# Layer 0 of a two-layer graph network: score, mask and sort operands read from PSUM, the leaky ReLU as a maximum of two exponentials, seven row buffers

## What was changed

In layer 0 the pair scores `z` lie in PSUM, two banks of their own. ScalarE takes two exponentials of them, of z/5 - 2 into SBUF (`low`) and of z - 2 in place; VectorE takes the larger of the two and the lower clip in one instruction on PSUM and SBUF, and the shares are a plain minimum of that and the mask. `bend` comes one set later in VectorE's order, and `pairs` waits for the shares of two sets before, since the scores stay in one buffer. The window's numbers, which the mask is made with, are copied to PSUM once. In the sorts of chunks 1 to 3 ScalarE copies the upper halves of the keys to PSUM ahead of each compare step, and VectorE reads the lower halves from SBUF and the upper ones from PSUM. The row and score-window buffers go from four to seven; the staging of the projection moves into the row buffers, and small PSUM buffers are merged. Outside this layer, semaphores of the two fallback functions are merged, and those are not executed with these inputs.

```diff
@@ -47,7 +47,7 @@
 UNIT = 4
 COPIES = 4
 WIN0 = 80
-SLOTS = 4
+SLOTS = 7
 CHUNKS = 4
 CHUNK_TILES = TILES // CHUNKS
 CHUNK_SETS = CHUNK_TILES // UNIT
@@ -246,28 +246,32 @@
         spread, widest, widest_row = one("spread", [P, CHUNKS + 1, 2]), one("widest", [P, 2]), one("widest_row", [1, 2])
         line = one("line", [P, 2])
         ends, ends1_i = one("ends", [P, 2, 4]), one("ends1_i", [P, 4], I32)
-        w_in_sb = one("w_in_sb", [P, D])
         den, rden, std, rstd, shift = (one(n, [P, NB]) for n in ("den", "rden", "std", "rstd", "shift"))
         stats, mv = one("stats", [P, NB, 6]), one("mv", [P, NB, 2])
         off = one("off", [P, TILES])
         base_row = one("base_row", [1, SETS], I32)
         rows_all = one("rows_all", [P, SLOTS, UNIT, HW])
-        work = one("work", [P, 8, UNIT * WIN0])
+        masks_all, lows_all = one("masks_all", [P, 2, UNIT * WIN0]), one("lows_all", [P, 2, UNIT * WIN0])
         shares_uw = one("shares_uw", [P, (2 * UNIT + SLOTS) * WIN0])
         kw, kT, att_sb = one("kw", [P, D + 2]), one("kT", [P, D]), one("att_sb", [P, 2])
-        ones = one("ones", [P, P])
-        ps_agg = psum("ps_agg", [P, 2, 2, 512])
+        ones, w_in_sb = one("ones", [P, P]), kT
+        ps_agg, ps_z = psum("ps_agg", [P, 2, 512]), psum("ps_z", [P, 2, 512])
         ps_sort = psum("ps_sort", [P, COLS])
-        ps_base, ps_small = psum("ps_base", [P, 512]), psum("ps_small", [P, 512])
+        ps_base, ps_win = psum("ps_base", [P, 512]), psum("ps_win", [P, 512])
         base_d = nc.dram_tensor("at_base_d", [SETS], I32, kind="Internal")
         rows = [rows_all[:, j] for j in range(SLOTS)]
         share = [shares_uw[:, q * UNIT * WIN0:(q + 1) * UNIT * WIN0].rearrange("p (t x) -> p t x", t=UNIT) for q in range(2)]
         uw = [shares_uw[:, (2 * UNIT + j) * WIN0:(2 * UNIT + j + 1) * WIN0] for j in range(SLOTS)]
         u_out = shares_uw[0:1, 0:NB * P]
-        z, bent, grown, mask = ([work[:, 2 * k + q, :].rearrange("p (t x) -> p t x", t=UNIT) for q in range(2)] for k in range(4))
-        rows_flat, work_flat = rows_all[:].rearrange("p j t x -> p (j t x)"), work[:].rearrange("p k x -> p (k x)")
+        z, mask, low = ([t[:, q, 0:UNIT * WIN0].rearrange("p (t x) -> p t x", t=UNIT) for q in range(2)]
+                        for t in (ps_z, masks_all, lows_all))
+        sums_of = [ps_agg[:, q, 0:2 * WIN0].rearrange("p (k x) -> p k x", k=2) for q in range(2)]
+        win_no = ps_win[:, 0:WIN0]
+        uppers = ps_sort[:, 0:COLS // 2]
+        rows_flat = rows_all[:].rearrange("p j t x -> p (j t x)")
         xt = [rows_flat[:, q * NB * P:(q + 1) * NB * P] for q in range(2)]
-        hv_rows = [work_flat[:, q * NB * HW:(q + 1) * NB * HW].rearrange("p (b x) -> p b x", x=HW) for q in range(2)]
+        hv_rows = [rows_flat[:, 2 * NB * P + q * NB * HW:2 * NB * P + (q + 1) * NB * HW].rearrange("p (b x) -> p b x", x=HW)
+                   for q in range(2)]
         step_low, step_high = keys[1][:, 0:STEPS], keys[1][:, STEPS:2 * STEPS]
         base_all = keys[1][:, 0:STEPS].bitcast(I32)
         x_step, y_step, x1_step = (t.rearrange("p (b x) -> p b x", x=P) for t in (
...
@@ -314,6 +319,17 @@
 
             v = t[:].rearrange("p (n h x) -> p n h x", h=2, x=dist)
             return v[:, :, 0, :], v[:, :, 1, :]
+
+        HALVES = sum(kind in ("flip", "half") for kind, *_ in PLAN)
+
+        def upper(t, size):
+
+            return t[:].rearrange("p (n x) -> p n x", x=size)[:, :, size // 2:size]
+
+        def lifted_upper(dist, turned):
+
+            v = uppers.rearrange("p (n x) -> p n x", x=dist)
+            return v[:, :, dist - 1::-1] if turned and dist > 1 else v
 
         def mirrored(t, size):
@@ -401,7 +417,7 @@
         def _(dve):
             def sort(k):
 
-                first = k * SORT_STEPS
+                first, moved = k * SORT_STEPS, (k - 1) * HALVES
                 for kind, arg, step, turns, where in PLAN:
                     a, b = keys[where], keys[1 - where]
                     a_i, b_i = a[:].bitcast(I32), b[:].bitcast(I32)
@@ -425,12 +441,20 @@
 
                         (a0, a1), (b0, b1) = mirrored(a, arg), mirrored(b, arg)
                         dve.wait_ge(sorting, first + step)
+                        if k:
+                            moved += 1
+                            dve.wait_ge(lifted, moved)
+                            a1 = lifted_upper(arg // 2, True)
                         nc.vector.tensor_tensor(b0, a0, a1, ALU.min)
                         nc.vector.tensor_tensor(b1, a0, a1, ALU.max).then_inc(sorting, 1)
                     elif kind == "half":
 
                         (a0, a1), (b0, b1) = halves(a, arg), halves(b, arg)
                         dve.wait_ge(sorting, first + step)
+                        if k:
+                            moved += 1
+                            dve.wait_ge(lifted, moved)
+                            a1 = lifted_upper(arg, False)
                         nc.vector.tensor_tensor(b0, a0, a1, ALU.min)
                         nc.vector.tensor_tensor(b1, a0, a1, ALU.max).then_inc(sorting, 1)
                     elif kind == "to_columns":
@@ -491,9 +515,8 @@
             def bend(n):
 
                 q = n % 2
-                dve.wait_ge(z_ready, n + 1)
-                reached(dve, grown_ready, n - 1)
-                nc.vector.scalar_tensor_tensor(out=bent[q], in0=z[q], scalar=0.2, in1=z[q], op0=ALU.mult,
+                dve.wait_ge(grown_ready, n + 1)
+                nc.vector.scalar_tensor_tensor(out=z[q], in0=z[q], scalar=LOWEST, in1=low[q], op0=ALU.max,
                                                op1=ALU.max).then_inc(bent_ready, 1)
 
             def masks(n):
@@ -501,18 +524,17 @@
                 q = n % 2
                 dve.wait_ge(offsets_ready, n // CHUNK_SETS + 1)
                 reached(dve, share_ready, n - 1)
-                nc.vector.tensor_tensor(mask[q], c["win_no"][:].unsqueeze(1).to_broadcast([P, UNIT, WIN0]),
+                nc.vector.tensor_tensor(mask[q], win_no.unsqueeze(1).to_broadcast([P, UNIT, WIN0]),
                                         off[:, set_tiles(n)].unsqueeze(2).to_broadcast([P, UNIT, WIN0]),
                                         ALU.is_equal).then_inc(mask_ready, 1)
 
             def shares(n):
 
                 q = n % 2
-                dve.wait_ge(grown_ready, n + 1)
+                dve.wait_ge(bent_ready, n + 1)
                 dve.wait_ge(mask_ready, n + 1)
                 reached(dve, summed, n - 1)
-                nc.vector.scalar_tensor_tensor(out=share[q], in0=grown[q], scalar=LOWEST, in1=mask[q], op0=ALU.max,
-                                               op1=ALU.min).then_inc(share_ready, 1)
+                nc.vector.tensor_tensor(share[q], z[q], mask[q], ALU.min).then_inc(share_ready, 1)
 
             def add(n):
@@ -520,7 +542,7 @@
                 dve.wait_ge(summed, n + 1)
                 reached(dve, added, n)
                 window = acc[:, :, bass.ds(base, WIN0)]
-                nc.vector.tensor_tensor(window, window, ps_agg[:, n % 2, :, 0:WIN0], ALU.add).then_inc(added, 1)
+                nc.vector.tensor_tensor(window, window, sums_of[n % 2], ALU.add).then_inc(added, 1)
 
             def number():
...
@@ -631,19 +653,22 @@
             nc.vector.tensor_tensor(sign_row[:], sign[:, 0:LOG_P], sign[:, 1:LOG_P + 1], ALU.mult).then_inc(signs_ready, 1)
             dve.wait_ge(signs_ready, 3)
             dve.wait_ge(ka_ready, 1)
-            nc.vector.tensor_copy(kw[:, D:D + 2], ps_small[:, 0:2]).then_inc(kw_ready, 1)
+            nc.vector.tensor_copy(kw[:, D:D + 2], ps_base[:, 0:2]).then_inc(kw_ready, 1)
             for _ in sort(0):
                 pass
             for q in range(2):
                 dve.wait_ge(hv_stored[q], 16 * FILLS)
             dve.wait_ge(u_stored, 16 * NODE_STEPS)
+            nc.vector.tensor_copy(win_no, c["win_no"][:]).then_inc(signs_ready, 1)
+            dve.wait_ge(signs_ready, 4)
             dve.wait_ge(pool_set, 3)
             dve.wait_ge(base_moved, 32)
             late, step = number(), iter(())
             for k in range(CHUNKS):
                 turn = sort(k + 1) if k + 1 < CHUNKS else late
                 for n in range(k * CHUNK_SETS, (k + 1) * CHUNK_SETS):
-                    bend(n)
+                    if n >= 1:
+                        bend(n - 1)
                     masks(n)
                     if n >= 1:
                         shares(n - 1)
@@ -655,6 +680,7 @@
                     if n in update_at:
                         step = update(update_at[n])
                     next(step, None)
+            bend(SETS - 1)
             shares(SETS - 1)
             add(SETS - 2)
             add(SETS - 1)
...
@@ -716,9 +742,9 @@
                 pe.wait_ge(share_ready, n + 1)
                 reached(pe, added, n - 1)
                 for t in range(UNIT):
```

(73 more changed lines are left out.)

## The program it belongs to

```python
h = node_states @ kernel
e_feat = jnp.concatenate([h[src], h[dst]], axis=-1)
logits = jax.nn.leaky_relu((e_feat @ kernel_attention)[:, 0], negative_slope=0.2)
scores = jnp.exp(jnp.clip(logits, -2.0, 2.0))
denom = jax.ops.segment_sum(scores, src, num_segments=n_nodes)
alpha = scores / denom[src]
out = jax.ops.segment_sum(h[dst] * alpha[:, None], src, num_segments=n_nodes)
...
x = _layernorm(x + _L0_gnn_ref(x, edge_index_t, L0_gnn_kernel, L0_gnn_kernel_attention), axis=-1)
x = _layernorm(x + _L1_gnn_ref(x, edge_index, edge_weight, edge_attr_50, ...), axis=-1)
```

## Where the time went without the edit

| | |
|---|---|
| median of three executions | 8886.43 us (8884.58 to 8888.67) |
| the profiled execution | 8885.63 us, span 8883.9 us |
| layer 0 gathers (first and last start) | 268.0 to 4662.8 us |
| PE busy | 6433.8 us (72%) |
| POOL busy | 6398.1 us (72%) |
| DVE busy | 3670.6 us (41%) |
| ACT busy | 2013.1 us (23%) |

### Profiler output for the unedited kernel

The page is one execution under the profiler, slowest core; times in us unless marked ns, Lnnn a source line. Parts: engine busy times, 40 slices in busy tenths (PEclk is TensorE's granted clock), DMA queues, the critical chain, the costliest instruction groups (busy, mean ns, idle before and its releaser), DMA issues. The chain is left out here.

```text
span 8883.9 us, 118001 instructions
## 1 busy us (share of the span) xinstructions
PE 6433.8 (72%) x32272; PEld 5425.0 (61%) x32272; DVE 3670.6 (41%) x10458; ACT 2013.1 (23%) x5246; POOL 6398.1 (72%) x6503
## 2 busy tenths in 40 slices
PE   3567676676666667777776778877778777788776
PEld 1466666666666666666765556655656565566564
DVE  8554444544355444333333333333333333333334
ACT  1222222222222223333331111111111111111112
POOL 1677777777777777766765777777777777777774
PEclk7555555555555555555557888888888888888887
DMA  3232233323223223233332222222222222222223
GB/s 90 46 58 59 59 59 57 59 59 58 59 57 59 58 59 61 65 71 74 73 69 72 79 79 79 78 79 79 79 78 79 78 80 78 79 78 79 78 80 94
DMA packets 463591, 624.36 MB, mean 70 GB/s; under 512 B 229122, under 2 KB 305544, under 8 KB 462742
## 3 DMA queue, kind: packets, MB, share of 16 engines
q0 software_dynamic: 206848, 429.00, 21.1%
q1 hardware_dynamic: 218074, 172.14, 8.0%
q10 hardware_dynamic: 38332, 19.47, 0.8%
HBM read 594.22 MB, written 25.90 MB: 70 GB/s over the span
## 5 line engine op out<-in xcount | busy, mean ns | idle before, releaser
L396 POOL DMA_INDIRECT at_rows_all<-hv,dst_i x3232 | 3284.3, 1016 | 1352.6 <-issue 897.6
L1272 POOL DMA_INDIRECT co_h_src<-h,co_src_i x3232 | 3059.0, 946 | 1044.5 <-issue 950.7
L719 PE MATMUL at_ps_agg<-at_shares_uw,at_rows_all 128*128 128x80 f32 x6464 | 1570.6, 423 | 1307.2 <-DVE at_shares_uw L514 1306.7
L719 PEld LDWEIGHTS at_ps_agg<-at_shares_uw,at_rows_all 128*128 128x128 f32 x6464 | 1411.3, 322 | 1463.7 <-DVE at_shares_uw L514 1448.9
L1328 DVE TENSOR_TENSOR co_msg<-co_ps_f,co_h_src 128x512 f32<-128x512 f32 x808 | 558.7, 691 | 2652.6 <-issue 1511.7
L822 ACT ACTIVATE at_work<-at_shares_uw,at_rows_all 128x80 f32<-128x80 f32 x3232 | 902.6, 350 | 3151.1 <-DMA at_rows_all<-hv,dst_i 2898.0
L1377 PE MATMUL co_ps_agg<-co_share,co_msg 128*128 128x64 f32 x6464 | 972.2, 299 | 859.9 <-DVE co_msg L1328 859.3
L721 PE MATMUL at_ps_agg<-at_shares_uw,at_ones 128*128 128x80 f32 x6464 | 1499.5, 411 | 0.0
L1377 PEld LDWEIGHTS co_ps_agg<-co_share,co_msg 128*128 128x128 f32 x6464 | 884.2, 212 | 968.0 <-DVE co_msg L1328 564.2
L1362 PEld LDWEIGHTS co_ps_f<-co_w_sb,co_hid 128*128 128x128 f32 x6464 | 1190.3, 230 | 423.4 <-issue 361.5
L721 PEld LDWEIGHTS at_ps_agg<-at_shares_uw,at_ones 128*128 128x128 f32 x6464 | 1429.0, 323 | 0.0
(11 more groups left out here) (149 smaller groups left out, 2416.2 us busy)
## 6 DMA issues: line engine op xcount, KB each, us to landing
co_at<-in_attr SPq DMA_DIRECT2D x404, 256.0 KB
at_rows_all<-hv,dst_i POOLq DMA_INDIRECT x3232
co_h_src<-h,co_src_i POOLq DMA_INDIRECT x3232
at_shares_uw<-u_d SPq DMA_DIRECT2D x808, 40.0 KB, 2.9
hv<-at_work ACTq DMA_DIRECT2D x14, 458.5 KB, 5.6
at_rows_all<-in_xT SPq DMA_DIRECT2D x14, 448.0 KB, 4.6
at_keys<-in_x SPq DMA_DIRECT2D x14, 448.0 KB, 3.8
x<-at_sign_row ACTq DMA_DIRECT2D x14, 448.0 KB, 3.1
```

Of the source, the lines that this page charges most:

```text
L396: pool.indirect_dma_start(rows[j][:, t, :], None, hv[:, :], bass.IndirectOffsetOnAxis(e["dst_i"][:, n * UNIT + t:n * UNIT + t + 1], 0)).th ...
L719: nc.tensor.matmul(ps_agg[:, q, 0, 0:WIN0], rows[j][:, t, 0:D], share[q][:, t, :], start=t == 0, stop=t == UNIT - 1)
L1272: pool.indirect_dma_start(h_src[q][:, t, :], None, h1[:, :], bass.IndirectOffsetOnAxis(src_i[q][:, t:t + 1], 0)).then_inc(gathered[2 * q + ...
```

## Timing with the edit

The edit saved 3.9% of the run time.

| kernel | median | range |
|---|---|---|
| before | 8887.55 us | 8884.58 to 8894.36, 4 executions |
| after | 8540.76 us | 8539.95 to 8543.49, 4 executions |

The ratio after to before is 0.9609 (95% interval 0.9595 to 0.9624): 346.8 us faster. The forecast was 8600 us.

What follows compares the result with a forecast made beforehand. GpSimd's gathers, issued one after another, were taken to bound layer 0. Gains of 211 us in chunks 0 to 2 and 75 us in the last chunk sum to 286 us, so 8600 us, 8 times in 10 between 8535 and 8680.

Steps and rivals of the forecast that it cites:

- What bounds the stage: Layer 0: GpSimd, issuing gathers one after another, bounds it; layer 1 is untouched.
- The main cause: Layer 0: gathers stretch beside compares reading both operands from SBUF; one of 1.39 us lies across two of them.
- the longest gather, 3684 ns: Layer 0: longest gather 3684 ns against layer 1's 1020 ns, at the same median of 944 ns.
- Layer 1's VectorE: Layer 1: VectorE has a like busy share but reads one operand from PSUM in its big multiply.
- Chunks 0 to 2: 211 us: Layer 0, chunks 0 to 2: reaching layer 1's pace gives back 2424 x 0.087 = 211 us.
- Last chunk: 75 us: Layer 0, last chunk: 149 us possible, only half counted, 75 us, because the closer ScalarE-VectorE loop must also carry node updates.
- The loop itself: Layer 0: pairs, two exponentials, bend, mask and shares add up to some 4 us, against 5.0 us for four gathers.
- ScalarE's extra work: Per set: an exponential (0.55 us) and, in sorting chunks, a copy (some 0.6 us); 880 us become about 1,500, off the path.
- The strongest other side: Layer 0: the loop takes over 5.5 us and paces it at 808 x 5.6 us; program near 9010 us; slower 0.05.

## Review

### Why the prediction was right, and where a term was off

The forecast was a gain of 286 us, to 8600 us. The gain was 346.8 us, to 8540.76 us, near the fast end of the stated range of 8535 to 8680. The mechanism was right; 60 of the 61 us between the two lie in one term, the last chunk.

**What bounds the stage (right).** The forecast took GpSimd's gathers as what paces layer 0, one after another, and so counted time per gather. The gathers of layer 0 went from 4394.8 to 4043.5 us, which is all of the gain of 346.8 us and a little more; layer 1 did not move.

**The main cause (right).** Gathers stretch beside VectorE instructions that read both operands from SBUF, and one operand in PSUM ends it. The mean gather went from 1016 to 947 ns, which is 224.5 us of the 351 us that layer 0's gathers gained; the other 126.6 us are waits for a free row buffer that seven buffers took away. With the kernel after changed only so that all these pairs lie in SBUF again, it took 8751.0 us, 210 us more, at a mean of 1012 ns. With only the sort's compares put back it lost 99 us, and with only the three instructions of each set (bend, mask, shares) 85 us.

The forecast named the compares alone. In the kernel before, about as many of the 826 gathers of over 1.0 us end 0.8 us behind one of the set's three instructions (405) as behind a compare (399). This cost it nothing, since it sized the gain by the pace per gather, which holds both. It also took the longest gather, 3684 ns, as a sign of the same thing, but that one lies beside a single long instruction that the change left as it was, and it is there after too, with 3547 ns. Layer 1's VectorE, which the forecast called about as busy as layer 0's (35%), is so beside the last chunk (33%) but not beside chunks 0 to 2 (48%).

The Trainium skill, page "SBUF — State Buffer", section "Who interferes with whom", states this: a VectorE instruction with two SBUF inputs contends with a GpSimd instruction that reads SBUF, because its second input comes through a shared read interface. The traces agree for the gathers, which read their row numbers from SBUF: 343 took over 1.0 us with the compares alone back on SBUF pairs, 17 in the kernel after.

**Chunks 0 to 2: 211 us (right).** 2424 gathers at a pace of 1.338 us were to come down to 1.251 us. They came down to 1.249, from 3245.3 to 3029.3 us: 216 us, of which 206 are busy time of the gathers and 10 waits for a buffer.

**Last chunk: 75 us (the step that missed; it was 135).** The forecast counted half of the possible 149 us. After the change ScalarE and VectorE form a closer loop: the scores of a set may be written only when the shares of two sets before are done. That loop was thought to hold back part of the gain beside the node updates. The chunk went from 1149.5 to 1014.2 us: 117 us of waits for a buffer and 18 us of stretched gathers gone. The loop does stall, as the waits of the kernel after in 3300 to 4300 us show (who waits for whom, us in total, times, longest):

```profile
ACT at_ps_z L848 <- DVE at_shares_uw L537: 245.1, 105, 6.1
POOL at_rows_all L412 <- issue: 230.7, 757, 0.3
...
ACT at_ps_z L848 <- DMA at_shares_uw<-u_d: 83.2, 12, 8.6
...
POOL at_rows_all L412 <- PE at_ps_agg L747: 11.9, 39, 0.3
```

But none of it reaches GpSimd, whose longest idle time there is 0.3 us. What counts is the time from a set's first gather to the end of its sum, for so long its buffer is taken. Counted over the trace, its median is 18.4 us in chunks 0 to 2, but it is up to 33.3 us in the last chunk. Four gathers take 5.0 us, so four buffers cover 20 us and seven cover 35. The margin is small: all seven were in use at 16 of the last chunk's 202 sets, and once a buffer came free only 1.7 us ahead of its gather. So the loop's hold-ups were real, and seven buffers were just enough for them; the forecast halved the term without working out how long a buffer is taken. The loop itself was sized at 4 us and took 3.2 in a set of chunk 0 (1004.03, the first score, to 1007.26, the end of the shares).

**The buffers.** With four of them and PSUM operands the kernel took 8724.8 us, 184 us more than after, and GpSimd waited 188 us for a free buffer where the kernel before had waited 127. With four buffers and all pairs in SBUF it took 8904.2 us, 0.22% slower than the kernel before (interval 0.12% to 0.31%). In that run GpSimd waited 160 us, so the closer loop frees buffers later even while gathers are slow. The parts are: new order with its extra ScalarE work about +20 us, operands -179 us with four buffers or -210 us with seven, buffers -153 us with SBUF pairs or -184 us with PSUM operands. Which of the two looks larger depends on which is counted first: against the kernel before, the new order with the operands alone gains 155 us and with the buffers alone 129 us.

**ScalarE's extra work (path right, size too high).** The forecast gave ScalarE 1.15 us more per set in chunks 0 to 2, off the path. By its busy time and the sets in the stretch it rose from 1.57 to 2.30 us, so 0.73 us per set, and 501 us over the whole kernel. Two things were left out: the two exponentials overlap (they start 0.41 us apart at 0.51 and 0.48 us each), and only 432 of the 606 sets carry a copy. It stayed off the path, as GpSimd waited for nothing.

**The strongest other side (did not come).** If the chain from a set's scores to its shares had taken over 5.5 us, it would have paced the layer in place of the four gathers' 5.0 us; it measured 3.2 us.

### What to carry to other kernels

Where GpSimd issues gathers back to back and bounds a stage, look at the mean duration of a gather beside its median (1016 against 944 ns here), and at what VectorE runs beside the long ones; the longest alone can mislead, as it did here. With operand pairs in SBUF the mean rose by 65 ns in 947, and one operand in PSUM took that away at an unchanged VectorE duration, even when it needed an extra ScalarE copy. Count a stretched gather in full, since more buffers do not absorb time on the bounding engine itself; count waits for a buffer apart, and size them by the longest time that a buffer is taken against the number of buffers times the producer's pace (33.3 against 35 us here).

### What the runs showed of the hardware

**A gather is held at one point, near its start.** With the compares alone put back to SBUF, by the time from the start of a pair's first compare (L456) to the start of the gather (counted over the trace):

```
gather starts      gathers   over 1.0 us   mean ns
0.1 us before         21          0          945
0 to 0.1 us after     50         36         1293
0.1 to 0.2 us         93         93         1350
0.2 to 0.3 us         53         53         1257
0.3 to 0.4 us         39         39         1150
0.4 to 0.5 us         50         50         1045
0.5 to 0.6 us         51          0          960
```

It is the start that counts, not the overlap: gathers that begin just ahead of a compare lie beside almost all of it and are not slower. The step is sharp: no gather that starts up to 0.03 us after the compare is longer than 1.0 us, and each that starts 0.04 to 0.5 us after it is. In the kernel before, 822 of the 826 gathers of over 1.0 us end 0.79 to 0.85 us after the end of a VectorE instruction, and only 182 of the 2,406 others do. A plain gather takes 0.944 us, so by an estimate from these times the point lies some 0.13 us in. The cost then depends on how the two engines fall in step, and that may be why the put-backs do not add up (184 and 210 us); this last step is argued, not measured by itself.

**A long instruction holds a gather for as long as it runs.** From the timeline of after, the longest instruction with two SBUF operands that was left:

```profile
3384.40 3.52 DVE L596 TENSOR_TENSOR out_f<-out_f,at_keys 128x3232 f32<-128x3232 int32 x1
3385.19 3.55 POOL L412 DMA_INDIRECT at_rows_all<-hv,dst_i  x1 [0.30 <-issue]
```

The gather ends at 3388.74, 0.82 us after the instruction (3387.92). The same instruction held the longest gather of the kernel before, that of 3684 ns. The Trainium skill, page "SBUF — State Buffer", section "Who interferes with whom", says of VectorE's 2-port modes that whoever issues first gets the shared ports for the whole instruction and the other fully blocks. This instruction has two SBUF inputs instead, and the trace shows a gather blocked in the same way. The other way round it does not: 21 compares on SBUF pairs that had a gather start up to 0.1 us ahead of them took 700 ns in the mean against 684, though the gather runs for 944, so a gather does not hold VectorE for its whole length.

**One operand can hold it too.** A pass over 1024 numbers with one operand, from SBUF to SBUF, did the same in the kernel after:

```profile
1297.73 0.75 DVE L439 TENSOR_SCALAR at_keys<-at_keys,at_lane_sign 128x1024 f32<-128x1024 f32 x1
1297.86 1.44 POOL L412 DMA_INDIRECT at_rows_all<-hv,dst_i  x1 [0.30 <-issue]
```

0.75 us for 1024 numbers is 1.8 times the rate of the compares (0.68 us for 512). Layer 1's 3,232 passes of 64 numbers from SBUF, some 315 ns each, hold no gather for long: its longest is 1020 ns. What sets the two apart is open. Of the 17 gathers of over 1.0 us in the kernel after, five lie beside an instruction with two SBUF operands, eleven beside passes with one operand or none over 216 to 3,232 numbers, and one is the first gather of the layer.
